# Queries and keys of an attention block turned once in fp32 and repeated into term rows through DRAM, with a new head order and joined weight tables

**Trace summary.** One profiled execution on the slowest core, in us unless ns is written; L12 is line 12 of the kernel. 1 busy time (PEld: TensorE's weight loads), 2 busy tenths in 40 slices (PEclk: granted clock), 3 DMA queues, 4 the chain that ended last, 5 costly groups with the idle time before them and its releaser, 6 DMA issues.

```text
span 965.0 us, 22282 instructions
## 1 busy us (share of the span) xinstructions
PE 789.5 (82%) x7280; PEld 548.7 (57%) x7280; DVE 741.5 (77%) x2195; ACT 759.0 (79%) x1068; POOL 474.8 (49%) x623
## 2 busy tenths in 40 slices
PE   3557599888889689988899899989999898885773
PEld 3414266665666566756576666667676675663221
DVE  6798878878487586866968688695858779779686
ACT  3279678779788598767989898799988888687890
POOL 1047834368888853433656576464543444334230
PEclk9668799999999799989999999999999999998875
DMA  7901144345666665444666757766566677660221
GB/s 208 406 28 37 35 126 115 108 129 140 172 159 157 152 177 159 137 137 118 168 194 193 199 146 196 184 169 181 164 177 202 192 208 216 184 176 9 66 66 44
DMA packets 146402, 145.55 MB, mean 151 GB/s; under 512 B 38176, under 2 KB 101408, under 8 KB 146288
## 3 DMA queue, kind: packets, MB, share of 16 engines
q1 hardware_dynamic: 137424, 125.90, 47.3%
q0 software_dynamic: 8864, 18.24, 5.3%
HBM read 110.95 MB, written 33.11 MB: 149 GB/s over the span
## 4 chain that ended last, share of the span: by engine, by line
PE 30%; DVE 29%; POOL 15%; ACT 10%; issue 8%; SPq 4%; DMA 3%; DVEq 0%
POOL rows_in L564 9%; PE ps_y L683 6%; PE ps_hid L816 6%; PE ps_misc L804 5%; ACT probs L594 4%; POOL probs L541 4%; ACT probs L602 3%; PE ps_score L668 3%; PE ps_misc L691 2%; POOL rows_out L572 2%; ACT hT L628 2%; PE ps_misc L743 2%; DVE xn_half L1191 2%; DVE xn_half L1186 2%; PE ps_misc L798 2%
## 5 line engine op out<-in xcount | busy, mean ns | idle before, releaser
L594 ACT ACTIVATE probs<-ps_score 128x1024 f32<-128x1024 f32 x320 | 325.4, 1055 | 61.9 <-PE ps_score L668 60.6
L541 POOL TENSOR_SCALAR_AFFINE_SELECT probs<-probs 128x512 f32<-128x512 f32 (+1 forms) x320 | 184.9, 602 | 274.6 <-ACT probs L602 274.2
L602 ACT ACTIVATE probs<-probs 128x2048 f32<-128x2048 f32 (+1 forms) x128 | 302.6, 2364 | 1.5
L628 ACT ACTIVATE hT<-ps_hid,b_t 128x128 f32<-128x128 f32 x596 | 173.3, 396 | 100.9 <-PE ps_hid L816 100.7
L572 POOL DMA_INDIRECT rows_out<-o_row,xs x149 | 151.9, 1020 | 146.9 <-DVE o_row L1142 118.1
L683 PE MATMUL ps_y<-probs,v_aug 128*32 128x512 f32 (+3 forms) x2048 | 181.1, 475 | 23.0 <-POOL probs L541 23.0
L816 PE MATMUL ps_hid<-xsT,w_t 128*128 128x128 f32 x1192 | 166.5, 285 | 9.9 <-DMA b_t<-in_b1t 4.6
L804 PE MATMUL ps_misc<-w_t,hT 128*128 128x128 f32 x1192 | 164.8, 284 | 2.2 <-DVE o_row L1138 2.2
L816 PEld LDWEIGHTS ps_hid<-xsT,w_t 128*128 128x128 f32 x1192 | 152.2, 200 | 13.6 <-DMA b_t<-in_b1t 7.7
L804 PEld LDWEIGHTS ps_misc<-w_t,hT 128*128 128x128 f32 x1192 | 157.2, 204 | 3.2 <-DVE o_row L1138 2.8
L668 PE MATMUL ps_score<-qT,kT 64*128 64x512 bf16 (+3 forms) x1024 | 118.0, 312 | 37.8 <-ACT probs L594 33.7
(11 more groups left out here) (124 smaller groups left out, 932.3 us busy)
## 6 DMA issues: line engine op xcount, KB each, us to landing
w_t<-in_w1t SPq DMA_DIRECT2D x149, 256.0 KB
w_t<-in_w2t SPq DMA_DIRECT2D x149, 256.0 KB
rows_in<-probs SPq DMA_DIRECT2D x18, 580.5 KB, 8.4
xs<-rows_in SPq DMA_DIRECT2D x149, 64.5 KB, 3.0
b_t<-in_b SPq DMA_DIRECT2D x149, 64.0 KB
space<-rows_out SPq DMA_DIRECT2D x16, 512.0 KB, 5.1
x_res<-in_x SPq DMA_DIRECT2D x16, 256.0 KB, 3.7
out<-xn_half SPq DMA_DIRECT2D x16, 256.0 KB, 3.2
```

Of the source, the lines that this page charges most:

```text
L541: nc.gpsimd.affine_select(out=part, in_=part, compare_op=ALU.is_ge, fill=0.0, base=0, pattern=[[0, n] for n in part.shape[1:-1]] + [[1, P] ...
L594: nc.scalar.activation(probs[g % 2][:, k * SLOT:(k + 1) * SLOT], ps_score[(SLOTS * g + k) % 2][:, :], ACT.Tanh, scale=1.0 / (CAP * HD ** 0 ...
L602: nc.scalar.activation(v, v, ACT.Exp, scale=CAP).then_inc(exp_done, 1)
L628: last = nc.scalar.activation(hT[m % T_RING][:, c * P:(c + 1) * P], ps_hid[:, c * P:(c + 1) * P], ACT.Relu, bias=b1_t[m % B_RING][:, c:c + 1])
```

**Timings so far.**

| | before |
|---|---|
| median of 3 runs | 970.51 us |
| profiled execution, its own time | 966.75 us |
| its span | 965.0 us |
| TensorE matmul busy | 789.5 us (82%) |
| VectorE busy | 741.5 us (77%) |
| ScalarE busy | 759.0 us (79%) |
| GpSimd busy | 474.8 us (49%) |
| moved by DMA | 145.55 MB |
| mean granted TensorE clock | 0.923 |

**Reference program.**

```python
xn = layernorm(x)
q, k, v = xn @ w_q, xn @ w_k, xn @ w_v           # 16, 4, 4 heads of 8
q, k = rope(rms_norm(q)), rope(rms_norm(k))
s = tanh(q @ k.T / sqrt(8) / 50) * 50             # each k, v head serves 4 q heads
y = softmax(where(causal, s, -inf)) @ v
attn = y @ w_o
# experts: E = 8, D = 128, F = 512
top_v, top_i = top_k(xn @ Wr.T + br, 2); w = softmax(top_v)
ffn = sum_j w[j] * (relu(xn @ W1[i_j].T + b1[i_j]) @ W2[i_j].T + b2[i_j])
out = x + attn + layernorm(xn + ffn, gamma, beta)
```

**Modification.**

- Queries: after the rotation the fp32 query columns are transposed (`q_turn`, four 128x128) and then split into three bf16 parts of 128x512. DMAs write each part into its 2 or 3 term rows of a DRAM tensor, and one DMA loads the whole back as `qT`. Before, VectorE split, repeated the parts along the free axis and TensorE transposed 32 bf16 tiles.
- Keys: split first, then one transpose of the three parts together (`k_turn`, four tiles), and the same way through DRAM.
- Head order: the columns of w_q and the rows of w_o are reordered at load, so that `kT` has two pair rows instead of four, and two key heads share one PSUM accumulation of `ps_y`, which is copied, transposed and normalised twice per batch instead of four times.
- Weight tables: W1 with b1, and W2 with b2, are joined once in DRAM. A slot then has two weight loads instead of four, and W1's buffer is released by the ReLU (`hid_free`).
- The zero rows have a tile of their own; the transfers of zeros to DRAM are issued in three places, and the first tanh of step 1 no longer waits for them. Normalising and projecting run one batch further ahead.

```diff
-    rms = [("qk_rms", 0, k) for k in range(5)] + [("split", 0, k) for k in range(4)]
+    rms = [("qk_rms", 0, k) for k in range(5)] + [("split_k", 0), ("q_turn", 0), ("k_turn", 0), ("qk_store", 0)]
...
-    return out + [("k_transpose", 0, 0), ("k_transpose", 0, 1)] + [("q_transpose", 0, t) for t in range(T)]
+    return out + [("qk_load", 0), ("zero", 0), ("tables",)]
...
 
-    return ((("normalise_x", b + 1), s(0), s(1), "slot", ("y_transpose", b - 1, 2), s(2), "slot", ("exp", b, 0, 0),
-             ("x_transpose", b + 1), s(3), ("pv", b - 1, 3, 0), "slot", s(4), ("pv", b - 1, 3, 1), "slot", ("exp", b, 0, 1),
-             ("qkv", b + 1, 0), ("qkv", b + 1, 1), "slot"),
-            (("qk_rms", b + 1, 0), s(0), s(1), "slot", ("y_transpose", b - 1, 3), ("qk_rms", b + 1, 1), s(2), "slot",
-             ("qk_rms", b + 1, 2), ("exp", b, 1, 0), s(3), ("qk_rms", b + 1, 3), "slot", ("pv", b, 0, 0), s(4), "slot",
-             ("exp", b, 1, 1), ("qk_rms", b + 1, 4), ("pv", b, 0, 1)),
-            (("split", b + 1, 0), s(0), s(1), "slot", ("y_tok", b - 1), s(2), ("split", b + 1, 1), "slot", ("exp", b, 2, 0),
-             s(3), ("split", b + 1, 2), "slot", ("y_transpose", b, 0), ("pv", b, 1, 0), s(4), "slot", ("split", b + 1, 3),
-             ("exp", b, 2, 1), ("out_proj", b - 1), ("pv", b, 1, 1), "slot"),
-            (s(0), s(1), "slot", ("k_transpose", b + 1, 0), s(2), ("k_transpose", b + 1, 1), "slot", ("exp", b, 3, 0),
-             ("q_transpose", b + 1, 0), s(3), ("y_transpose", b, 1), ("q_transpose", b + 1, 1), "slot", ("pv", b, 2, 0),
-             ("q_transpose", b + 1, 2), s(4), "slot", ("q_transpose", b + 1, 3), ("exp", b, 3, 1), ("pv", b, 2, 1)))[g]
+    ahead = (("normalise_x", 1), ("x_transpose", 1), ("qkv", 1, 0), ("qkv", 1, 1)) if (b, g) == (0, 0) else ()
+    return (ahead + (("qk_rms", b + 1, 0), s(0), s(1), "slot", ("qk_rms", b + 1, 1), s(2), "slot", ("qk_rms", b + 1, 2), ("exp", b, 0, 0),
+                     s(3), ("pv", b - 1, 3, 0), "slot", s(4), ("qk_rms", b + 1, 3), ("pv", b - 1, 3, 1), "slot", ("exp", b, 0, 1),
+                     ("qk_rms", b + 1, 4), "slot"),
+            (("split_k", b + 1), s(0), s(1), "slot", ("y_transpose", b - 1, 1), ("q_turn", b + 1), s(2), "slot", ("exp", b, 1, 0),
+             ("k_turn", b + 1), s(3), "slot", ("pv", b, 0, 0), s(4), ("qk_store", b + 1), "slot", ("exp", b, 1, 1), ("pv", b, 0, 1)),
+            (s(0), s(1), "slot", ("y_tok", b - 1), s(2), ("qk_load", b + 1), "slot", ("exp", b, 2, 0),
+             s(3), "slot", ("pv", b, 1, 0), s(4), "slot", ("exp", b, 2, 1), ("out_proj", b - 1), ("pv", b, 1, 1), "slot"),
+            (("normalise_x", b + 2), s(0), s(1), "slot", s(2), ("x_transpose", b + 2), "slot", ("exp", b, 3, 0), s(3), ("y_transpose", b, 0),
+             ("qkv", b + 2, 0), "slot", ("pv", b, 2, 0), ("qkv", b + 2, 1), s(4), "slot", ("exp", b, 3, 1), ("pv", b, 2, 1)))[g]
...
+            def qk_store(b):
+
+                par = b % 2
+                if b >= 2:
+                    sp.wait_ge(qk_loaded[par], QK_LOADS * (b // 2))
+                sp.wait_ge(q_split, 4 * b + 4)
+                for n in range(3):
+                    c = len(range(3 * n, min(3 * n + 3, TERMS)))
+                    sp.dma_start(q_terms[par].rearrange("(r t) c -> r t c", t=TERMS)[:, 3 * n:3 * n + c, :],
+                                 q_parts[:, n, :].unsqueeze(1).broadcast_to([P, c, SEQ])).then_inc(q_stored, 16)
+                sp.wait_ge(*freed(("k_turn", b)))
+                for n in range(3):
+                    c, rows = len(range(n, TERMS, 3)), KV * HD
+                    sp.dma_start(k_terms[par].rearrange("(r t) c -> r t c", t=TERMS)[:, n:TERMS:3, :],
+                                 k_parts[n * rows:(n + 1) * rows, :].unsqueeze(1).broadcast_to([rows, c, SEQ])).then_inc(k_stored, 16)
+
+            def qk_load(b):
+
+                par = b % 2
+                sp.wait_ge(q_stored, 48 * (b + 1))
+                sp.wait_ge(k_stored, 48 * (b + 1))
+                if b >= 2:
+                    sp.wait_ge(score_full, (b - 1) * KV * SLOTS)
+                sp.dma_start(qT[par][:, :, :], q_terms[par].rearrange("(j p) c -> p j c", p=P)).then_inc(qk_loaded[par], 16)
+                sp.dma_start(kT[par][:, :, :], k_terms[par].rearrange("(j p) c -> p j c", p=P)).then_inc(qk_loaded[par], 16)
+
...
+            def tables():
+
+                both = w1_b1.rearrange("p (e c) -> p e c", e=E)
+                sp.dma_start(both[:, :, 0:F], w1t.rearrange("p (e c) -> p e c", e=E)).then_inc(w1_b1_made, 16)
+                sp.dma_start(both[:, :, F:F + FC], b1t.rearrange("p (e c) -> p e c", e=E)).then_inc(w1_b1_made, 16)
+                both = w2_b2.rearrange("p (e c) -> p e c", e=E)
+                sp.dma_start(both[:, :, 0:F], w2t.rearrange("p (e c) d -> p e (c d)", e=E)).then_inc(w2_b2_made, 16)
+                sp.dma_start(both[:, :, F:F + D], b2.unsqueeze(0).broadcast_to([P, E, D])).then_inc(w2_b2_made, 16)
...
                 if n >= W_RING:
-                    sp.wait_ge(hid_full, n - W_RING + 1)
+                    sp.wait_ge(hid_free, n - W_RING + 1)
                 e = sp.value_load(tile_e[0:1, n:n + 1], min_val=0, max_val=E - 1)
-                sp.dma_start(w1_t[n % W_RING][:, :], w1t[:, bass.ds(e * F, F)]).then_inc(w1_loaded[n % W_RING], 16)
-                sp.dma_start(b1_t[n % B_RING][:, :], b1t[:, bass.ds(e * FC, FC)]).then_inc(w1_loaded[n % W_RING], 16)
+                c = F + FC
+                sp.dma_start(w1_t[n % W_RING][:, :], w1_b1[:, bass.ds(e * c, c)]).then_inc(w1_loaded[n % W_RING], 16)
 
             def load_w2(n):
 
                 e = sp.value_load(tile_e[0:1, n:n + 1], min_val=0, max_val=E - 1)
-                sp.dma_start(w2_t[n % W_RING][:, :].rearrange("p (k d) -> p k d", d=D),
-                             w2t[:, bass.ds(e * FC, FC), :]).then_inc(w2_loaded[n % W_RING], 16)
-                sp.dma_start(b2_t[n % W_RING][:, :], b2[bass.ds(e, 1), :].broadcast_to([P, D])).then_inc(w2_loaded[n % W_RING], 16)
+                c = F + D
+                sp.dma_start(w2_t[n % W_RING][:, :], w2_b2[:, bass.ds(e * c, c)]).then_inc(w2_loaded[n % W_RING], 16)
...
+            pool.wait_ge(w_loaded, 16 * W_LOADS)
+            for s in range(2):
+                for p in range(2):
+                    at = (2 * s + p) * REP * HD
+                    nc.gpsimd.tensor_copy(w_qkv[:, at:at + REP * HD].rearrange("k (v a d) -> k v a d", v=2, a=2),
+                                          w_q_rows.rearrange("k (p a s v d) -> k p s v a d", p=2, a=2, s=2, v=2)[:, p, s])\
+                        .then_inc(w_ordered, 1)
...
-                if n == 1 and k == 0:
-                    for h in range(len(PARTS)):
-                        act.wait_ge(zeroed[h], 16 * ZERO_DMAS[h])
...
-                    pe.wait_ge(kq_ready, b + 1)
+                    pe.wait_ge(qk_loaded[par], QK_LOADS * (b // 2 + 1))
...
-                    last = nc.tensor.matmul(dst[:, at:at + cols], kT[par][rows, (g - head % 2) % KV, i * P:(i + 1) * P],
+                    last = nc.tensor.matmul(dst[:, at:at + cols], kT[par][rows, g % 2, i * P:(i + 1) * P],
...
-                    if n >= 1:
-                        pe.wait_ge(y_free, n)
+                    if g % 2 == 0 and n >= 2:
+                        pe.wait_ge(y_free, n // 2)
                 for i in (0,) if half == 0 else range(1, T):
                     for h in range(REP):
                         at = PLACE[h, i]
-                        last = nc.tensor.matmul(ps_y[32 * h:32 * h + 32, i * P:SEQ], v_aug[b % 2][:, i, g, :],
-                                                probs[g % 2][:, at:at + SEQ - P * i], start=(i == 0), stop=(i == T - 1),
+                        last = nc.tensor.matmul(ps_y[32 * h:32 * h + 32, i * P:SEQ], v_aug[b % 3][:, i, g % 2, h % 2, :],
+                                                probs[g % 2][:, at:at + SEQ - P * i], start=(i == 0 and g % 2 == 0), stop=(i == T - 1 and g % 2 == 1),
                                                 skip_group_check=True)
...
-            def k_transpose(item):
-                _, b, which = item
-                pe.wait_ge(rows_ready, b * 9 + 9)
+            def q_turn(item):
+
+                b = item[1]
+                pe.wait_ge(rope_ready, b + 1)
+                four_transposes(fill(pe, item), lambda t: qk_a[:, t, 0:HEADS, :].rearrange("p h d -> p (h d)"))
+
+            def k_turn(item):
+
+                b = item[1]
+                pe.wait_ge(k_split, 4 * b + 4)
                 bank = fill(pe, item)[:, :].bitcast(bf16)
-                for v in range(2):
-                    for t in range(T):
-                        at, pair = (v * T + t) * P, 2 * which + v
-                        last = nc.tensor.transpose(bank[:, at:at + P],
-                                                   k_rows[:, t, pair:pair + 2, :, :].rearrange("p v r d -> p (v r d)"),
-                                                   ident_b[:, :])
```

(175 more changed lines are left out.)

78 lines of the change are left out of this document (43 added, 35 removed).

**Forecast.** VectorE was fullest in the opening, GpSimd's scatters mattered from 170 to 350 us, and TensorE set the later middle's pace. Savings of 28 + 15 + 10 + 3 = 56 us gave about 914 us, range 885 to 945.

**After the run.** Change in run time: +1.2%.

The changed kernel takes 980.87 us (median of 8 runs, 973.97 to 986.79) against 969.08 us before, measured beside it. The ratio is 1.0121, with a 95% interval from 1.0085 to 1.0157: about 12 us slower. Forecast was 914 us.

A forecast was written before the change was run, and what follows sets the result against it.

The forecast's parts named there:

- the rest of the sum: Beside the front's 10 us: 28 us from TensorE's pace, 15 from its waits for VectorE, 3 from the tail.
- TensorE sets the pace, so 36 us less of its work are 28 us less time: Between 170 and 870 us, cheaper transposes save TensorE about 36 us, some 28 of them where it sets the pace.
- mostly off the path: VectorE's relief of about 120 us shortens only TensorE's waits for it, some 30 us between 170 and 870 us.
- 15 us were booked: TensorE's waits for VectorE between 170 and 870 us, some 30 us, shrink perhaps by half.
- ScalarE stands close behind: In the later middle, 550 to 750 us, ScalarE is close behind TensorE, which is busy 186.1 of 200 us.
- the rival with 0.07: Whole kernel slower, about 985 us: round trips, late weights and SyncE stalls add 1.1 us per step, 70 us; chance 0.07.
- The front ends 10 us better: Opening loses about 8 us, but VectorE's relief in the first 170 us leaves the front 10 us better.
- The loss before the first tanh: Opening loses about 8 us: seven more weight loads, GpSimd's reordering, a DRAM store and load before the first scores.
- the give-back: VectorE's relief gives back 8 us per batch prepared in its busy first 170 us.
- VectorE's size: VectorE's work over the whole kernel falls by about 120 us of 741, after some 70 us of new splits and copies.
- The tail: The end of the kernel gives some 3 us.

**Why the prediction was wrong.**

**The main cause.** The round trip through DRAM, with the order of the parts that it goes with, costs more than the rest of the change brings. With the preparation of the next batch spread out again and round trips made for batches 0 and 1 only (later batches score against old rows), the changed kernel takes 936.58 us, 32 us less than before. The full change takes 980.87 us: 44 us more, which makes 12 us slower out of 32 us faster. Either half alone gives back little. Without the later round trips but in the new order the kernel takes 968.71 us, 12 us less; spread out but with all round trips it takes 982.09 us, since TensorE then waits 71.7 us for key rows instead of 20.5. That the preparation was squeezed together so that the rows arrive in time is read from the diff; that undoing it exposes their arrival was measured.

The forecast of 914 us is 67 us under the result. Those 44 us are the larger part. Some 23 more are the opening, even in the kernel of 936.58 us: the first tanh of its step 8 comes 13 us later than before (at 152.4 us for 139.2), where 10 us earlier were forecast. From there on that kernel is 46 us faster than before, as the rest of the sum had it (28 + 15 + 3), but at other places: 31 us up to step 52 and 15 behind it, where 43 and 3 were forecast. That the total agrees is in part luck.

**"TensorE sets the pace, so 36 us less of its work are 28 us less time."** The mechanism holds in the old order. In the kernel before, leaving the splits, the row copies and the transposes of queries and keys out from batch 2 on took 47.7 us off TensorE's work, 125.7 off VectorE's and 59 us off the time (from 973.09 us, measured beside it, to 913.82). In the changed kernel the transposes of y, queries and keys take 43 us less in the middle part (74.8 to 31.5 us), more than forecast, but TensorE as a whole is busy only 21 us less, and its idle time grew by 39.5 us. Its other work is the same and took longer, at a mean granted clock of 0.888 instead of 0.923: the score matmuls 124.1 us for 118.0, those with W2 171.0 for 164.8, the projections 34.0 for 27.3. The forecast counted what was taken off an engine and didn't look at where the new order puts the rest.

**The step that failed: the order of the parts, and a round trip counted at nothing.** The sum that gave 914 us has no term for either; the trip stood only in a rival. VectorE's work was called "mostly off the path", and 15 us were booked because TensorE's waits for it, put at 30 us in the middle part, could only shrink. They were 43.2 us and are 36.7, so 6.5 us came, while its waits for ScalarE rose from 18.5 to 43.3 us and those for transfers from 4.6 to 15.2. A step is one batch and one key head g, and small TensorE results share a ring of two PSUM banks. The new order makes roots, scaling, rotation, key split and query split of the next batch in the steps g = 0 and g = 1, in front of the copies that free these banks. Steps 36, 37, 38 and 39 of the changed kernel (busy us of PE, PEld, DVE, ACT, POOL; clock, DMA share, GB/s):

```profile
571.90:584.20 12.30, 9.69 (x94) 6.36 (x92) 11.41 (x42) 12.27 (x21) 7.86 (x11) 1.00 0.34 101
584.20:603.50 19.30, 15.17 (x118) 11.13 (x119) 13.68 (x39) 12.54 (x21) 9.03 (x12) 0.82 0.76 225
603.50:615.80 12.30, 11.13 (x106) 7.70 (x104) 6.56 (x18) 12.27 (x21) 8.36 (x12) 1.00 0.78 231
615.80:630.50 14.70, 13.91 (x122) 10.07 (x123) 11.01 (x35) 12.38 (x20) 7.91 (x10) 1.00 0.87 259
```

These are g = 0, 1, 2, 3 of batch 9. VectorE is busy for 11.41 of 12.3 us in g = 0 and for 6.56 of 12.3 in g = 2. In the kernel before it was no less full in these steps of batch 9 (11.16 of 12.9 us, 13.25 of 14.0, 13.06 of 14.0, 9.55 of 14.5): the difference is not how full it is but what stands in front of the copies. The bill comes at the start of g = 1, here in the timeline of VectorE and of TensorE:

```profile
585.08 1.83 DVE L1021 TENSOR_TENSOR qk_b<-qk,sin 128x320 f32<-128x320 f32 x2
586.95 0.82 DVE L1025 TENSOR_TENSOR qk_a<-qk_a,qk_b 128x640 f32<-128x640 f32 x1
587.69 0.28 DVE L1181 COPY xsT<-ps_misc 128x128 f32<-128x128 f32 x1
587.89 0.28 DVE L1185 TENSOR_TENSOR o_row<-ps_misc,w_t 128x128 f32<-128x128 f32 x1
```

```profile
584.41 1.13 PE L872 MATMUL ps_hid<-xsT,w_t 128*128 128x128 f32 x8 [0.48 <-ACT hT L689]
588.32 0.63 PE L752 MATMUL ps_misc<-ident,y_raw 128*128 128x128 f32 x4 [2.78 <-DVE o_row L1185]
590.09 1.09 PE L752 MATMUL ps_misc<-ident,qk_a 128*128 128x128 f32 x4 [1.15 <-DVE o_row L1185]
...
593.05 1.92 PE L860 MATMUL ps_misc<-w_t,hT 128*128 128x128 f32 x8
...
597.81 1.06 PE L860 MATMUL ps_misc<-w_t,hT 128*128 128x128 f32 x8
```

The rotation runs to 587.8 us, the two short copies that free a bank come after it, and TensorE waits 2.78 and 1.15 us for them. After that idle time the same eight matmuls took 1.92 us and, 5 us later, 1.06: from 585.0 to 589.0 us TensorE is busy for 1.17 of 4.0 us at a granted clock of 1.00, then the clock is 0.50 from 589.2 to 595.9 us (1.2 instead of 2.4 GHz) and 1.00 again from 596.0 us on. The Trainium skill, page "TensorE: Matmul & The Clock Gate", section "What's actually happening", says that the gate passes a share of the pulses according to how busy the engine has been; the trace agrees, as the clock falls behind the idle time.

Over the seven batches of steps 24 to 51 the step g = 1 takes 17.46 us against 13.95 before, which eats the 2.8 us won in g = 0 and 2. In it TensorE waits 2.6 us for VectorE (0.6 before), and the granted clock is 0.89. With the preparation spread out it takes 12.95 us, with 0.1 us of such waits and a clock of 1.00; the turns of queries and keys, some 1.8 us of TensorE, have then moved to g = 2.

**ScalarE stands close behind.** The prediction named this neighbour and gave it no term. Steps g = 0 and 2 of the changed kernel take 12.3 us with ScalarE busy for 12.27 of them. With a third of each second exp left out and no later round trips they fell by 0.7 us of 0.85, and g = 1 didn't fall. So the relief couldn't have gone much further where it did work.

**The traffic, the rival with 0.07.** The prediction had named it: 40 MB more, late weights, SyncE's in-order queue stalled on the stored rows, 985 us. The sign and the size of the outcome are that rival's (192.05 MB in place of 145.55; 980.87 us), but late weights are only a part of the cause. Added to the kernel before, the same transfers cost 48 us (1017.36 us), with 32.3 us of waits for weights in 438 us of the middle part; in the changed kernel there are 9.7 us of such waits in 417.6. One reason can be in the same change: with the joined weight tables undone it takes 1011.18 us, 23 to 30 us more, so the tables are worth that beside this traffic. The mean DMA share of the kernel before, 0.57 to 0.65, did not show such waits coming. What counts is the moment: a load of expert weights (W1) issued 2.4 us behind the 1.25 MB of rows landed after 7.8 us and not after 3.0.

**"The front ends 10 us better."** It ends 11 us worse: the first tanh of step 8 comes at 150.4 us for 139.2. The loss before the first tanh was forecast at 8 and is 10.4 us. Of the give-back 6.4 us came by step 3; then batch 1's scores waited 11.6 us, for rows queued behind zeros and tables. Putting those stores later moved step 4 from 99.9 to 90.2 us and step 8 not at all (150.4 and 150.7). With the joined tables and their copies left out, step 8 starts at 145.0 us. So about half of the 11 us go with the tables, for which the prediction had no term, at either of the two places where their copies stood. What sets the rest, GpSimd's scatters or another limit, was not isolated.

**VectorE's size** was about right: 104 us less, where 120 were forecast. The four pieces of the query split took 41 us together, the key split and copy 26.8, near the 70 us forecast for them. The tail gave 9.5 us from step 52 on, where 3 were forecast.

What stays open: in the spread order the round trips cost 45 us (982.09 less 936.58). TensorE waits some 50 us more for key rows there, and for weights 6.9 us against 5.8, so late weights are hardly a part of it; but how much of the rows' late arrival is other traffic in front of them, and how much SyncE's waits and the transfers themselves, is not known. Nor is it known whether an order exists in which the rows come in time and the preparation is still spread.

**What to carry to other kernels.**

A round trip through DRAM that takes work off the busiest engines has two prices that no engine's busy time showed here: the distance at which its producers must run ahead, and the transfers that queue behind it. Look in the list of parts at what must now be made earlier, and which short copies that free shared banks come to stand behind it; then cost the step that carries most, not the average of the four. Before a relief is believed or given up, leave the relieved work out of the old kernel and the new work out of the new one, and change the order both with and without the new work. Here the last of these told most: the two halves of the price are 12 and 32 us when taken off one after the other, and taking off the second one first gives nothing (982.09 us).

**What the runs showed of the hardware.**

- 2.5 MB of stores and loads per batch, with the waits they need, cost 48 us over 16 batches at a mean DMA share of 0.70 in steps 24 to 52 (0.62 without them): TensorE waited 32.3 us for weights there, although the share leaves room.
- Issues held SyncE's queue far longer behind a backlog of transfers: in the changed kernel the four table copies from DRAM to DRAM took 0.92, 5.41, 5.26 and 7.36 us to issue, where other issues take about half a microsecond. The same four took 0.63, 1.88, 2.76 and 7.61 us at another place in the order, and a store of query rows just behind them 3.98 us, so the copy's kind alone does not set the time; what does was not isolated.
- TensorE's idle time cost more than itself: in the kernel with the spread order the mean granted clock of steps 24 to 52 was 0.99 without and 0.95 with the later round trips, and TensorE was busy 343.6 and 352.4 us with the same work.
